# First expert layer: a looped convolution, with the top-two search in the router and the place table formed ahead of the convolution

### Which function is being tuned?

```python
def _L0_ffn_ref(x, ...):                       # B, T, d = 4, 746, 128
    rc = gelu(conv1d_same(xt, rc_w1, rc_b1))   # 3 taps
    logits = conv1d_same(rc, rc_w2, rc_b2)     # 10 experts
    vals, idx = top_k(logits, 2)
    gates = zeros.at[n, idx].set(softmax(vals))
    h = elu(einsum('nd,edh->enh', x2, e_w1) + e_b1)      # 10 x 128 x 512
    eo = einsum('enh,ehd->end', h, e_w2) + e_b2
    y = einsum('end,ne->nd', eo, gates)
    sh = silu(conv1d_same(xt, sh_w1, sh_b1))   # 9 taps, 128 -> 512
    sh = conv1d_same(sh, sh_w2, sh_b2)         # 1 tap, 512 -> 128
    return layer_norm(residual + y + sh) * ln_g + ln_b
```

### What was edited?

The search for the two best experts moves from `sorted_experts` into the router, done for each batch row after its logits. In `sorted_experts` VectorE now makes the one-hot sums first, then splits the first quarter of z and the weights, then makes places and table, then the gates and the other three quarters of z. TensorE runs `rank` first (into `ob[0]`), then the transposes of z, then waits for the table, and runs the convolution as a loop of two iterations, each of two units and their two projections; after the blocks it runs the same loop again, waiting first for the last block's output. The queue that loads the weights issues the sort's constants first. The GpSimd program is unchanged.

```diff
@@ -1300,7 +1300,7 @@
 ZERO_ROWS = 11
 
 
-def conv_router(nc, io, K, lg, xs):
+def conv_router(nc, io, K, best, at, xs):
 
     zT = K["zT"]
     with ExitStack() as ctx:
@@ -1310,11 +1310,12 @@
         b1 = a.sb("b1", [P, 1])
         b2 = a.sb("b2", [P, E0])
         rc = a.sb("rc", [P, 1 + LP + 1])
+        lg = a.sb("lg", [P, TOK_TILES, E0])
         zeros = a.sb("zeros", [P, ZERO_ROWS * P])
         c_ps = [a.ps(f"c_ps{i}", [P, BANK]) for i in range(2)]
         l_ps = a.ps("l_ps", [P, TILES, E0])
-        w_in, filled, zeroed, xs_zero, conv_done, rc_done, l_done, lg_ready = (a.sem(n) for n in (
-            "w_in", "filled", "zeroed", "xs_zero", "conv_done", "rc_done", "l_done", "lg_ready"))
+        w_in, filled, zeroed, xs_zero, conv_done, rc_done, l_done, lg_ready, best_ready, found = (a.sem(n) for n in (
+            "w_in", "filled", "zeroed", "xs_zero", "conv_done", "rc_done", "l_done", "lg_ready", "best_ready", "found"))
         block = ctx.enter_context(nc.Block())
 
         @block.sync
@@ -1364,17 +1365,25 @@
             nc.vector.memset(rc[:], 0.0).then_inc(filled, 1)
             nc.vector.memset(zeros[:], 0.0).then_inc(zeroed, 1)
             dve.wait_ge(w_in, 64)
-            with dve.Fori(0, B) as b:
+            for b in range(B):
+                tiles = range(b * TILES, (b + 1) * TILES)
                 dve.wait_ge(l_done, b + 1)
-                nc.vector.tensor_tensor(lg[:, bass.ds(b * TILES, TILES), :], l_ps[:],
+                nc.vector.tensor_tensor(lg[:, b * TILES:(b + 1) * TILES, :], l_ps[:],
                                         b2[:, :].unsqueeze(1).to_broadcast([P, TILES, E0]), ALU.add).then_inc(lg_ready, 1)
-            dve.wait_ge(lg_ready, B + 1)
-
-
-def sorted_experts(nc, io, K, lg, y, xs, ys):
+                dve.wait_ge(lg_ready, b + 2)
+                for t in tiles:
+                    nc.vector.max(best[:, t, :], lg[:, t, :]).then_inc(best_ready, 1)
+                dve.wait_ge(best_ready, (b + 1) * TILES)
+                for t in tiles:
+                    nc.vector.max_index(at[:, t, :], best[:, t, :], lg[:, t, :]).then_inc(found, 1)
+            dve.wait_ge(found, TOK_TILES)
+
+
+def sorted_experts(nc, io, K, best, at, y, xs, ys):
 
     zT = K["zT"]
-    E, NB, UNITS, FIRST_UNITS = E0, NB0, 2 * B, 4
+    E, NB, UNITS, FIRST_B = E0, NB0, 2 * B, 2
+    FIRST_UNITS = 2 * FIRST_B
     W_B1, W_B2 = 2 * HID, 2 * HID + HJ
     WID = W_B2 + P
     W_BUFS, X_BUFS, Y_BUFS = 4, 4, 3
@@ -1395,8 +1404,6 @@
         sort_c = a.sb("sort_c", [P, SORT_COLS[E]])
         lower_in = a.sb("lower_in", [P, 2, P])
         lower = a.sb("lower", [P, 2, P], BF16)
-        best = a.sb("best", [P, TOK_TILES, 8])
-        at = a.sb("at", [P, TOK_TILES, 8], U32)
         atf = a.sb("atf", [P, TOK_TILES, 2])
         g = a.sb("g", [P, 2, TOK_TILES])
         ge = a.sb("ge", [P, 2, TOK_TILES])
@@ -1425,9 +1432,9 @@
         ob = [a.ps(f"ob{i}", [P, BANK]) for i in range(2)]
         tr = [a.ps(f"tr{i}", [P, BANK]) for i in range(2)]
 
-        w_in, consts_in, high, z_split, w_split, z_full, z_tok_ready, best_ready, found, diff_ready, exp_ready, chain = (
-            a.sem(n) for n in ("sh_in", "consts_in", "high", "z_split", "w_split", "z_full", "z_tok_ready", "best_ready",
-                               "found", "diff_ready", "exp_ready", "chain"))
+        w_in, consts_in, high, z_split, w_split, z_full, z_tok_ready, diff_ready, exp_ready, chain = (
+            a.sem(n) for n in ("sh_in", "consts_in", "high", "z_split", "w_split", "z_full", "z_tok_ready", "diff_ready",
+                               "exp_ready", "chain"))
         both_ready, ranked, pos_ready, table_ready = (a.sem(n) for n in ("both_ready", "ranked", "pos_ready", "table_ready"))
         scattered, gathered = K["scattered"], K["gathered"]
         h_full, h_done, o_full, y_done = (a.sem(n) for n in ("h_full", "h_done", "o_full", "y_done"))
@@ -1459,10 +1466,9 @@
 
         @block.sync
         def _(sp):
-            sp.dma_start(w1[0][:], io["sh_w1"][:, 0, :]).then_inc(w1_in[0], 16)
             sp.dma_start(sort_c[:], io["sort0"]).then_inc(consts_in, 16)
             sp.dma_start(lower_in[:], io["sort_lower"]).then_inc(consts_in, 16)
-            for k in range(1, TAPS_S):
+            for k in range(TAPS_S):
                 if k >= 3:
                     sp.wait_ge(w_split, k - 2)
                 sp.dma_start(w1[k % 3][:], io["sh_w1"][:, k, :]).then_inc(w1_in[k % 3], 16)
@@ -1522,51 +1528,39 @@
 
         @block.tensor
         def _(pe):
-            for n in range(TOK_TILES // 4):
-                if n >= 2:
-                    pe.wait_ge(z_tok_ready, n - 1)
-                for i in range(4):
-                    b, t = divmod(n * 4 + i, TILES)
-                    at_col = LEAD + b * LP + t * P
-                    mm = nc.tensor.transpose(tr[n % 2][:, i * P:(i + 1) * P], zT[:, at_col:at_col + P], K["ident"][:])
-                mm.then_inc(z_full, 1)
-
-            def conv(u):
-                b, i = divmod(u, 2)
+            def conv(b, i):
                 if i == 0:
                     pe.wait_ge(z_split, b + 1)
-                if u == FIRST_UNITS:
-                    pe.wait_ge(hid_ready, 2 * NB)
                 for j in range(HJ):
-                    if u >= 1:
-                        pe.wait_ge(h_done, (u - 1) * HJ + j + 1)
+                    pe.wait_ge(h_done, b * (2 * HJ) + (i * HJ + j + 1))
                     for k in range(TAPS_S):
-                        if u == 0 and j == 0:
+                        if i == 0 and j == 0:
                             pe.wait_ge(w_split, k + 1)
                         js = slice(j * P, (j + 1) * P)
-                        start = b * LP + i * HALF + LEAD + k - TAPS_S // 2
+                        start = i * HALF + LEAD + k - TAPS_S // 2
                         mm = three_passes(nc, hb[j][:, 0:HALF + 1], (w1h[:, k, js], w1l[:, k, js]),
-                                          [part[:, start:start + HALF + 1] for part in z_parts],
+                                          [part[:, bass.ds(b * LP + start, HALF + 1)] for part in z_parts],
                                           start=(k == 0), stop=(k == TAPS_S - 1))
                     mm.then_inc(h_full, 1)
 
-            def project(u):
-                if u == 0:
-                    pe.wait_ge(w_in, 48)
-                pe.wait_ge(h_done, (u + 1) * HJ)
-                if FIRST_UNITS <= u < FIRST_UNITS + 2:
-                    pe.wait_ge(yo_ready, NB)
-                if u >= 2:
-                    pe.wait_ge(y_done, u - 1)
+            def project(b, i):
+                pe.wait_ge(h_done, b * (2 * HJ) + (i * HJ + 2 * HJ))
+                pe.wait_ge(y_done, b * 2 + (i + 1))
                 for j in range(HJ):
-                    mm = nc.tensor.matmul(ob[u % 2][:, 0:HALF], w2[:, j, :], hid[u % 2][:, j, :],
+                    mm = nc.tensor.matmul(ob[i][:, 0:HALF], w2[:, j, :], hid[i][:, j, :],
                                           start=(j == 0), stop=(j == HJ - 1))
                 mm.then_inc(o_full, 1)
 
+            def convolve(b0, b1):
+                with pe.Fori(b0, b1) as b:
+                    conv(b, 0)
+                    conv(b, 1)
+                    project(b, 0)
+                    project(b, 1)
+
             def rank():
                 pe.wait_ge(both_ready, 1)
-                pe.wait_ge(z_tok_ready, TOK_TILES // 4)
-                counts = tr[0][:, 0:(TOK_TILES + 1) * E].rearrange("p (t e) -> p t e", e=E)
+                counts = ob[0][:, 0:(TOK_TILES + 1) * E].rearrange("p (t e) -> p t e", e=E)
                 nc.tensor.matmul(counts, lower[:, 0, :], both[:], start=True, stop=False)
                 for t in range(TOK_TILES):
                     later = TOK_TILES - t
@@ -1605,13 +1599,19 @@
                                               w[n % W_BUFS][:, HID + j * P:HID + (j + 1) * P], start=(j == 0), stop=(j == HJ - 1))
                 mm.then_inc(s_full, 1)
 
-            conv(0)
             rank()
-            for u in range(1, FIRST_UNITS):
-                conv(u)
-                project(u - 1)
-            project(FIRST_UNITS - 1)
-            pe.wait_ge(y_done, FIRST_UNITS)
+            for n in range(TOK_TILES // 4):
+                if n >= 2:
+                    pe.wait_ge(z_tok_ready, n - 1)
+                for i in range(4):
+                    b, t = divmod(n * 4 + i, TILES)
+                    at_col = LEAD + b * LP + t * P
+                    mm = nc.tensor.transpose(tr[n % 2][:, i * P:(i + 1) * P], zT[:, at_col:at_col + P], K["ident"][:])
+                mm.then_inc(z_full, 1)
+            pe.wait_ge(w_in, 48)
+            pe.wait_ge(table_ready, 1)
+            convolve(0, FIRST_B)
+            pe.wait_ge(y_done, 2 * FIRST_B + 2)
             turn(0)
             turn(1)
             for n in range(NB):
@@ -1621,15 +1621,13 @@
                 if n >= 1:
                     second(n - 1)
             second(NB - 1)
```

(59 more changed lines are left out.)

### What did one profiled run look like?

One profiled execution on the slowest core, in us unless ns is written; L12 is line 12 of the kernel. 1 busy time (PEld: TensorE's weight loads), 2 busy tenths in 40 slices (PEclk: granted clock), 3 DMA queues, 4 the chain that ended last, 5 costly groups with the idle time before them and its releaser, 6 DMA issues. The chain is left out here.

```text
span 3426.9 us, 46388 instructions
## 1 busy us (share of the span) xinstructions
PE 2924.8 (85%) x15629; PEld 1885.1 (55%) x15629; DVE 1765.4 (52%) x3628; ACT 1350.4 (39%) x2746; POOL 116.9 (3%) x152
## 2 busy tenths in 40 slices
PE   5399999999499995758886899999499999949997
PEld 3254444444388893424444556565366666637775
DVE  3366666565244605441343577776477767542223
ACT  2155555554213412224221345554155555524443
POOL 0000000000022050000000000000100000000000
PEclk8589999999689997968765899999699999968998
DMA  2344444443123510001000313120232332101210
GB/s 89 104 137 134 134 134 136 137 137 105 73 83 129 191 41 4 0 0 44 6 0 6 136 67 134 67 105 30 73 92 62 78 75 63 29 6 74 74 49 23
DMA packets 151160, 262.32 MB, mean 77 GB/s; under 512 B 44316, under 2 KB 114844, under 8 KB 146508
## 3 DMA queue, kind: packets, MB, share of 16 engines
q1 hardware_dynamic: 140580, 244.65, 22.5%
q10 hardware_dynamic: 7360, 9.44, 0.9%
q0 software_dynamic: 3072, 6.30, 0.6%
HBM read 153.80 MB, written 69.35 MB: 65 GB/s over the span
## 5 line engine op out<-in xcount | busy, mean ns | idle before, releaser
L2536 ACT ACTIVATE lstm_gate<-lstm_g_ps,lstm_bias 128x373 f32<-128x373 f32 x368 | 209.8, 573 | 250.5 <-PE lstm_g_ps L2497 235.6
L927 DVE TENSOR_REDUCE rel_nmax<-rel_s_ps 128x1 f32<-128x746 f32 x192 | 179.1, 933 | 196.7 <-PE rel_s_ps L784 152.0
L3135 DVE TENSOR_REDUCE caus_nmx<-caus_a_ps 128x4 f32<-128x512 f32 (+5 forms) x352 | 215.8, 641 | 107.7 <-PE caus_a_ps L2951 105.0
L891 ACT ACTIVATE rel_probs<-rel_s_ps,rel_nmax 128x746 f32<-128x746 f32 x192 | 169.6, 883 | 253.2 <-DVE rel_nmax L927 150.4
L2497 PE MATMUL lstm_g_ps<-lstm_state,lstm_w 128*128 128x373 f32 x640 | 254.1, 479 | 6.7 <-DVE lstm_state L2619 4.1
L3086 ACT ACTIVATE caus_probsT<-caus_s_ps 128x512 f32<-128x512 f32 (+4 forms) x352 | 189.5, 558 | 150.8 <-PE caus_s_ps L2970 147.2
L2491 PE MATMUL lstm_g_ps<-lstm_xm,lstm_w 128*128 128x373 f32 x512 | 202.3, 477 | 0.0
L1237 ACT ACTIVATE moe_hid<-moe_h_ps,moe_w 128x373 f32<-128x373 f32 x256 | 135.4, 573 | 144.7 <-PE moe_h_ps L431 144.6
L2951 PE MATMUL caus_a_ps<-caus_ks,caus_qs 96*128 96x128 f32 (+6 forms) x768 | 180.3, 326 | 10.8 <-DVE caus_nmx L3135 10.6
L2970 PE MATMUL caus_s_ps<-caus_qs,caus_ks 98*128 98x128 f32 (+6 forms) x768 | 186.3, 333 | 0.5 <-ACT caus_probsT L3086 0.4
L795 PE MATMUL rel_t_ps<-tower_ident,rel_probs 128*128 128x128 f32 x1152 | 167.1, 283 | 4.4 <-DVE rel_probsT L690 4.2
(11 more groups left out here) (445 smaller groups left out, 5482.0 us busy)
## 6 DMA issues: line engine op xcount, KB each, us to landing
lstm_row<-gates SPq DMA_DIRECT2D x16, 1536.0 KB, 13.8
moe_ew<-in_moe_w SPq DMA_DIRECT2D x33, 578.0 KB, 3.7
moe_gate<-gates SPq DMA_DIRECT2D x8, 1536.0 KB, 7.0
caus_qs<-caus_xh SPq DMA_DIRECT2D x128, 93.2 KB, 2.1
caus_ks<-caus_xh SPq DMA_DIRECT2D x128, 93.2 KB, 2.1
lstm_row<-gates SPq DMA_DIRECT2D x8, 1152.0 KB, 7.5
rel_shear<-rel_probs SPq DMA_DIRECT2D x32, 256.0 KB, 2.8
rel_bias<-rel_r_sb SPq DMA_DIRECT2D x32, 255.0 KB, 2.0
```

The lines of the kernel that those rows point to most:

```text
L891: nc.scalar.activation(probs[now.slot][:, t, 0:L], s_ps[t % 2][:, 0:L], ACT.Exp, bias=nmax[now.slot][:, t:t + 1], accum_out=sums[now.slot] ...
L927: nc.vector.tensor_reduce(nmax[now.slot][:, t:t + 1], s_ps[t % 2][:, 0:L], AX.X, ALU.max, negate=True).then_inc(max_ready, 1)
L2536: nc.scalar.activation(gate[x % 3][g][:], g_ps[n % RING][:, 0:HALF], ACT.Tanh if g == 2 else ACT.Sigmoid, bias=b[:, e, g:g + 1]).then_inc( ...
L3135: nc.vector.tensor_reduce(nmx[0:rows, slot, heads[0]:heads[-1] + 1, t:t + 1], heads_of(bank[0:rows, :], heads, k1 - k0), AX.X, ALU.max, ne ...
```

### What were the times without the change?

| | before |
|---|---|
| median of 3 runs | 3433.21 us (3429.32 to 3433.87) |
| profiled execution | 3428.79 us, span 3426.9 us |
| TensorE matmul busy | 2924.8 us (85%) |
| VectorE busy | 1765.4 us (52%) |
| ScalarE busy | 1350.4 us (39%) |
| GpSimd busy | 116.9 us (3%) |
| 957 to 976 us (opening of the layer) | TensorE busy 14.96, VectorE 15.77, granted clock 0.59 |
| 976 to 1048 us (convolution) | TensorE busy 72.00, VectorE 19.05, granted clock 0.98 |
| 1048 to 1170 us (mostly blocks) | TensorE busy 112.50, VectorE 74.72, granted clock 0.99 |
| scatter by GpSimd | first at 997.24, last at 1056.97 us |
| gather by GpSimd | first at 1203.57 us |

### What did the forecast say?

TensorE was taken to bound the stage. A start 23 us later ends the first half 12 later; about 1.7 given back and under 1 added after the blocks sum to plus 11, 3444.5; predicted 3445 us, range 3437 to 3465.

### What happened to the run time?

Run time stayed within half a per cent, up by 0.35%.

| | before | after |
|---|---|---|
| median, 19 runs of each | 3429.34 us (3418.90 to 3434.64) | 3439.89 us (3432.80 to 3448.17) |
| ratio after / before | | 1.0035, 95% interval 1.0026 to 1.0044 |
| profiled execution, span | 3426.9 us | 3431.0 us |
| TensorE matmul busy | 2924.8 us | 2912.7 us |
| VectorE busy | 1765.4 us | 1767.9 us |

What follows compares the result with a forecast made beforehand.

Steps and rivals of the forecast that it cites:

- the z split and nine tap splits: In VectorE's serial chain ahead of the convolution: 957.1 to 975.3, or some 17.5 us without their first load wait.
- TensorE bounds the stage and has no gaps once the convolution runs: First expert layer's convolution: TensorE bounds the stage without gaps; one half-row unit costs 20.9 us.
- the start moves by 23 us and the end of the first half by only 12: First convolution half: start near 985, 23 us later; end near 1071 instead of 1059, the lost overlap being worth 12.
- The search's exposed end: Top-two search at the router's end: about 1.4 us of the last block stays exposed.
- the table chain: Last part of VectorE's serial chain, which TensorE awaits before the convolution: 5.4 us.
- The four units with their tail: First half of the convolution: four units at 20.9 us with their tail take 84.4 us.
- The constants' load: In the serial chain that TensorE awaits before the convolution: about 2 us.
- The restart at a low clock: Start of the convolution: TensorE restarting from idle at a low clock costs about 2 us (table shows 0.59).
- the first rows are ready, which gives back 1.7: Entry to the expert blocks: scatter starts 14 us earlier, the 2.37 us wait for rows goes, about 1.7 net gained.
- the wait for the last output costs under 1: After the expert blocks: the convolution now also waits for the last output, under 1 us more.
- The strongest way to no slowdown: Expert blocks: all 10.2 us of TensorE's waits for rows vanish, leaving about 3435 us; doubted; within 0.2% given 0.13.
- The fear that the loop's dynamic offsets slow each matmul: Convolution loop, unpriced in the sum: register work of 30 ns each over 864 matmuls would add 26 us.

### Why was the prediction right?

It forecast 3445 us from 3433, a slowdown of 11 to 12 us; measured were 12 us (ratio 1.0035, 1.0026 to 1.0044). The measured median, 3439.89, lies 5.1 us under the forecast. Of this 3.9 come from the start of the sum: the kernel before has its median at 3429.34 over 19 runs, and had it at 3433.21 over the three runs that the forecast started from. The total was right; its parts were so only in part, and some misses cancel or hide each other, as told below.

The main cause: the change holds TensorE, which bounds the stage, until VectorE and the load queue have finished work that used to run beside the convolution. The fourth convolution unit, which opens the way to the expert blocks, was done 13.0 us later (at 162.4 instead of 149.4 us, counted from the layer's first VectorE row, as are all times of the layer below), and experiments take this apart:

- 5.0 us is the wait for the place table. With that wait alone moved from ahead of the convolution to the first projection, the fourth unit came at 157.4 us of the layer instead of 162.4, and the kernel took 1.0023 times the kernel before (the changed kernel takes 1.0035).
- 4.0 us is the overlap of the first unit with the weights' tap splits. With the wait for the projection's weights and biases moved as well, the fourth unit came at 153.4 and the ratio fell to 1.0013. Holding the start of the old kernel until all nine taps were split cost the same: 4.1 us in the trace.
- 4.0 us is left, against 149.4 before. With both waits moved, as in the changed kernel, the ninth split ends at 70.3 us instead of 65.7, since the sort's first steps stand ahead of the splits. In the changed kernel these 4.7 us are 1.4 for the last row's share of the top-two search, 3.3 for the wait for the sort's constants and 2.0 for the one-hot sums and the small steps before them, less 2.0 by which the z split and nine tap splits take less (16.3 us instead of 18.2, mostly because they no longer wait 2.2 us for their loads). That the constants' wait passes on in full was tried: loading them in the router moved the fourth unit of the changed kernel from 162.4 to 159.0. The other shares are read from rows and were not tried alone, and why 4.7 at the splits became 4.0 at the fourth unit was not followed up.

The three steps are read from one trace of each kernel. The ratios fall in the same order, but their intervals overlap. The fourth unit comes at nearly the same time where it should: at 149.4 and 149.6 in the old kernel and in the old kernel changed only behind the blocks.

Point by point:

- That TensorE bounds the stage and has no gaps once the convolution runs: right. Behind the first unit, which is paced by the splits in the old kernel, the units follow each other without idle time (72.00 of 72 us busy before, from 976 to 1048; 82.37 of 82.40 after, from 983.6 to 1066), so what was lost at the start could not be made up in them.
- That the start moves by 23 us and the end of the first half by only 12: right, 23.8 and 13.0. The reason given, that the first unit had been slowed by the splits, holds: the old kernel lost only 4.1 us when its start was held back by 13.3. But the prediction put the whole 12 down to the overlap with the splits. Only 4 is that; the rest is the table and the sort's first steps, put in series with them.
- The chain's terms. The search's exposed end was put at 1.4 and measured 1.4; the table chain at 5.4, and it took 5.4. The four units with their tail were put at 84.4 us, and took 86.0 with about 1.8 of low clock in them, so 84.2. The constants' load was put at about 2 and measured 3.27; the z split and nine tap splits at some 17.5, and they took 16.3 (957.64 to 973.92 in the trace after the change). The two misses nearly cancel.
- A wait the prediction did not see: the projection's weights and biases were now also awaited ahead of the convolution. They are issued last, behind tap loads that wait for splits, and would have held the start at 70.2 us even without the table. It was hidden behind the longer wait for the table, so the sum came out right without it.
- The restart at a low clock was put at about 2 us. In the trace TensorE ran 3.6 us at a granted clock of 0.51, which is 1.2 of 2.4 GHz, after 14.8 us of idle time, and then at 1.00: about 1.8. The size was right, though its source, a mean clock of 0.59 over the old opening, shows no restart from idle: there the transposes ran at 0.50 and the split-paced matmuls from 965.5 us on at 0.51. The size is not fixed either: with the table wait alone moved, the clock was 0.50 for 5.7 us after 8.59 us of idle time. The Trainium skill, "TensorE: Matmul & The Clock Gate", Part 1, says that the throttled state is the default and that activity releases it; by that rule the restart after the idle time had to be slow, and the trace agrees with its 3.6 us.
- That the first rows are ready, which gives back 1.7: shown at the entry into the blocks, not behind them. The scatter began 13.4 us earlier, TensorE's wait for the first rows (2.37 us) went, and the step from the fourth unit to the first work of the blocks shrank from 6.6 to 4.0. But TensorE's later waits for rows grew from 7.8 to 8.9 us, and from the fourth unit to the last block's output it took 141.3 us instead of 141.5. The two other traces with the old opening have 142.3 and 143.5 there, the four others with the changed opening 141.5 to 142.3. So by the traces the gain is 0.3 us in this pair and 0.7 in the means, less than the spread between traces, and 1.7 is not shown.
- That the wait for the last output costs under 1: right for the wait, too low for the whole step. The step from last output to eighth unit grew from 84.9 to 86.3 us, by 1.4. The wait alone, put into the old kernel, cost 0.9; most of what remains, about 0.5, is the entry to the loop (with the loop written out the fifth unit starts 0.5 us instead of 1.1 behind the last output).
- The sum. In the traces of before and after, the parts are 13.0 at the fourth unit, 0.3 less from there to the last block's output, and 1.4 more from there to the eighth unit: 14.1, and 13.9 at the end of the layer. The 12 of the timing, with its interval of 8.9 to 15.1, holds this as well as the forecast's 11 to 12. That the forecast's sum lies nearer to the median ratio is in part luck: it credits a gain of 1.7 that the traces do not show.
- The strongest way to no slowdown, that all 10.2 us of waits for rows vanish from the blocks: it did not happen. TensorE still waited 8.9 us for rows there. The earlier scatter fills the buffers once; in the steady loop each load of rows waits, in the program, for a buffer that a block has freed.
- The fear that the loop's dynamic offsets slow each matmul: it did not happen. Written out, the same order of work took 1.0036 against 1.0035, and matmuls follow at 0.17 us in both forms. The Trainium skill, "Advanced Engine Details and Errata", Control Flow Timing, gives about 0.1 us for a compare-and-branch; from that figure the four turns of the loops would cost an estimated 0.4 us in all. No row here shows it apart: the first matmul pair of the second turn takes 0.79 instead of 0.51 us, but it does so in the written-out kernel too.

### What carries over to other kernels?

Work that runs beside the bounding engine is free until something makes that engine wait for it: before putting a result ahead of a long stretch, ask who needs it first, and place the wait there (here the blocks' loads and the scatter need the table, the convolution does not). When a start is delayed, price it by what the engine could have done in that time, not by the delay: 13 us of standing still cost 4 here, because the work was paced by its inputs and one tile of it, 4.6 us, was all that could have been done. And a wait moved out of the way shows the next one behind it, so moving one alone may test another thing than was meant; look for the waits that end last in the order of the load queue.

### What did the runs show that was not expected?

- The looped convolution keeps the pace of the written-out form, 0.17 us for each matmul of 374 columns at full clock, though TensorE's queue holds 196 more register instructions in its trace (1352 against 1156) over 864 such matmuls.
- The granted clock can fall under a split-paced unit, not only in idle time. In the kernel with both waits moved, TensorE was busy 5.48 of the 9.10 us up to 977.4 at a clock of 0.94, and then ran 6.00 us without a gap at 0.52 before it rose to 1.00; the old kernel shows the same from 965.5 to 979.3, 4 us beyond its last split. These are the rows of the view by windows (start:end, length, busy us of TensorE, weight load, VectorE, ScalarE and GpSimd, granted clock, DMA share, GB/s), of the kernel with both waits moved and then of the kernel before:

```profile
968.30:977.40 9.10, 5.48 (x27) 3.90 (x25) 8.37 (x19) 2.24 (x4) 0.00 (x0) 0.94 0.54 145
977.40:983.40 6.00, 6.00 (x20) 6.00 (x21) 5.48 (x18) 1.86 (x2) 2.03 (x2) 0.52 0.04 14
983.40:990.00 6.60, 6.60 (x40) 6.60 (x39) 6.12 (x9) 0.58 (x1) 5.08 (x6) 1.00 0.77 235
```

```profile
965.50:979.30 13.80, 11.44 (x31) 8.51 (x32) 12.65 (x75) 0.00 (x0) 0.00 (x0) 0.51 0.37 105
```

So an early start paced by its inputs loses part of its gain to the clock: 6.00 us at half speed is 3 us of work.
